# Scan, routing and feed-forward of an eight-layer kernel: transposes moved, shared-expert steps moved, two blocks joined

## The edit

Four things change. In the scan, TensorE's two transposes of the gate (`turn_gate`) come right behind those of alpha (`spread_alpha`), where a run of chunks 6 to 8 lay between; VectorE scales the gate (`gz * inv`) before it adds the bias to z. In the routing, the exponentials of the first half of the tokens are issued among the copies of the norm, all three gate and up products of the shared expert's first pass come before the mask's transposes, its first two hidden steps lie around `choose(1)` ahead of the mask, and the ten others are dealt out over `descend` by the same kind of rule. The order of the slots is made by one iota over 128 rows instead of two over 64, and the offset of the second half is taken off in the merge. Each ternary feed-forward is put into the block of its norm; its casts to `x_high` follow every fourth of the norm's copies, and the norm's turned tiles use banks of the feed-forward. Its body is otherwise the same.

```diff
 # norm_block, scalar
                         nc.scalar.activation(g.xT[:, :, t * P:(t + 1) * P], ps[t % ring][:], ACT.Copy).then_inc(stored, KD)
-                        if then and t >= behind:
+                        if then and then.logits and t >= behind:
                             then.keep_logits(act, t - behind)
+                        if then and then.quarter and t % 4 == 3:
+                            act.wait_ge(stored, (t + 1) * KD)
+                            then.quarter(act, t // 4)
 # ternary feed-forward
-def ternary_ffn_block(nc, g, layer, guT, wpT, moved, again):
+def ternary_ffn_parts(nc, g, s, guT, wpT, moved, again):
...
-        ss = s.ps("ss", [P, NU])
+    ss_bank = s.ps("ss", [P, D])
+    ss = ss_bank[:, 0:NU]
+    turns = [bank[:, 0:D].rearrange("p (k n) -> p k n", n=P) for bank in (y[0], y[1], ss_bank, gate[2])]
...
                 if j == 0:
                     pe.wait_ge(x_low, m + 1)
+                if i == 2:
+                    pe.wait_ge(x_high, rounds)
...
-                for c in range(rounds):
-                    F(xh[:, :, c * NT:(c + 1) * NT], g.xT[:, :, c * NT:(c + 1) * NT], ACT.Copy).then_inc(x_high, 1)
+    def quarter(act, c):
+        nc.scalar.activation(xh[:, :, c * NT:(c + 1) * NT], g.xT[:, :, c * NT:(c + 1) * NT], ACT.Copy).then_inc(x_high, 1)
...
-                norm_block(nc, g, layer, make=reload if again else keep)
-                ternary_ffn_block(nc, g, layer, guT, wpT, moved, again)
+                with Scope(nc, layer) as q:
+                    ffn = ternary_ffn_parts(nc, g, q, guT, wpT, moved, again)
+                    norm_block(nc, g, layer, make=reload if again else keep, then=ffn)
 # scan, tensor
                 if back:
                     spread_alpha()
-                part(range(6, 9))
-                if back:
                     turn_gate()
-                part(range(9, 12))
+                part(range(6, 12))
 # scan, vector
-                if front:
-                    dve.wait_ge(z_out, m + 1)
-                    wait(dve, gz_ready, m)
-                    V.tensor_tensor(zt[:], pZ[:], zb[:, ds((m // HB) * P, P)].unsqueeze(1).to_broadcast([P, TPB, P]),
-                                    ALU.add).then_inc(z_kept, 1)
                 if back:
                     dve.wait_ge(invc_ready, n + 1)
                     dve.wait_ge(gz_ready, n + 1)
...
                                     ALU.mult).then_inc(gn_ready, 1)
+                if front:
+                    dve.wait_ge(z_out, m + 1)
+                    wait(dve, gz_ready, m)
+                    V.tensor_tensor(zt[:], pZ[:], zb[:, ds((m // HB) * P, P)].unsqueeze(1).to_broadcast([P, TPB, P]),
+                                    ALU.add).then_inc(z_kept, 1)
 # routing, scalar: exps(act, r) holds the eight exponentials of half r
     def keep_logits(act, t):
+        if t == TILES - 4:
+            exps(act, 0)
 # routing, tensor
-        shared.gate_up(pe, 0, 0)
-        shared.gate_up(pe, 0, 1)
+        for j in range(shared.chunks):
+            shared.gate_up(pe, 0, j)
         pe.wait_ge(mask_ready, 1)
         pe.wait_ge(exp_ready, 2)
...
-        for j in range(2, shared.chunks):
-            shared.gate_up(pe, 0, j)
 # routing, vector
-        asked, done = [0], [0]
+        asked, done = [0], [2]
...
-            while done[0] * 27 < hidden_steps * asked[0] and done[0] < hidden_steps:
+            while (done[0] - 2) * 27 < (hidden_steps - 2) * asked[0] and done[0] < hidden_steps:
...
         scores(1)
+        shared.hidden(dve, 0, 0)
         choose(1)
-        dve.wait_ge(made, 4)
+        shared.hidden(dve, 0, 1)
+        dve.wait_ge(made, 3)
```

More of the change, by code:

```diff
@@ L122, in __init__ @@
         self.turns, self.gate, self.rounds, self.tiles, self.chunks = turns, gate, rounds, tiles, chunks
-class RouteParts:
-    def __init__(self, turns, sync, gpsimd, logits, keep_logits, tensor, scalar, vector):
+class StageParts:
+    def __init__(self, turns, gpsimd, tensor, scalar, vector, sync=None, logits=None, keep_logits=None, quarter=None):
+        self.quarter = quarter
         self.turns, self.sync, self.gpsimd, self.logits, self.keep_logits = turns, sync, gpsimd, logits, keep_logits
@@ L205, in _ @@
                     load(sp)
-                if then:
+                if then and then.sync:
                     then.sync(sp)
@@ L296, in _ @@
                     early.tensor(pe)
-                for t in range(TILES if then is None else TILES + behind + 2):
+                with_logits = then and then.logits
+                for t in range(TILES + behind + 2 if with_logits else TILES):
                     if t < TILES:
@@ L303, in _ @@
                         last.then_inc(turned, 1)
-                    if then and t >= behind:
+                    if with_logits and t >= behind:
                         pe.wait_ge(stored, min(t - behind + 1, TILES) * KD)
@@ L1030, in ternary_ffn_block @@
     two = range(2)
[L1031 to L1041, removed]
-        ss = s.ps("ss", [P, NU])
[L1043 to L1111, removed]
-                for c in range(rounds):
-                    F(xh[:, :, c * NT:(c + 1) * NT], g.xT[:, :, c * NT:(c + 1) * NT], ACT.Copy).then_inc(x_high, 1)
[L1114 to L1150, removed]
-                    dve.wait_ge(squared, b + 1)
-                    wait(dve, summed, m * (CH - 1) + j - 1)
-                    if j == 1:
-                        wait(dve, ss_out, m - 1)
-                    V.tensor_tensor(acc[m % 2][:], sq[(b - 1) % 3][:] if j == 1 else acc[m % 2][:], sq[b % 3][:],
-                                    ALU.add).then_inc(summed, 1)
-                for c in range(rounds):
-                    dve.wait_ge(x_high, c + 1)
-                    V.tensor_tensor(xl[:, :, c * NT:(c + 1) * NT], g.xT[:, :, c * NT:(c + 1) * NT],
-                                    xh[:, :, c * NT:(c + 1) * NT], ALU.subtract).then_inc(x_low, 1)
-                for i in range(STEPS + CH + LATE):
-                    b = i - CH - LATE
-                    if i < STEPS:
-                        dve.wait_ge(tanh_ready, i + 1)
-                        wait(dve, h_ready, i - 1)
-                        V.scalar_tensor_tensor(out=sg[i % 2][:], in0=th[i % 2][:], scalar=1.0, in1=gate[i % 3][:],
-                                               op0=ALU.add, op1=ALU.mult).then_inc(silu_ready, 1)
-                    if 1 <= i <= STEPS:
-                        low(i - 1)
-                    if i < STEPS:
-                        dve.wait_ge(up_out, i + 1)
-                        dve.wait_ge(silu_ready, i + 1)
-                        wait(dve, squared, i - 2)
-                        wait(dve, low_ready, i - 2)
-                        V.tensor_tensor(h[i % 3][:], sg[i % 2][:], up[i % 2][:], ALU.mult).then_inc(h_ready, 1)
-                    if 1 <= i <= STEPS:
-                        add_square(i - 1)
-                    if b >= 0 and b % CH == 0:
-                        n = b // CH
-                        dve.wait_ge(ss_out, n + 1)
-                        wait(dve, inv_ready, n - 1)
-                        V.tensor_scalar(ssum[n % 2][:], ss[:], 1.0 / H_FF, 4 * EPS_F32, ALU.mult, ALU.add).then_inc(ssum_ready, 1)
-                    if b >= 0 and b % 2 == 1:
-                        n, u = b // CH, b % CH // 2
-                        xt = g.x[:, n * NU + u, :]
-                        dve.wait_ge(inv_ready, n + 1)
-                        dve.wait_ge(y_half, b + 1)
-                        V.scalar_tensor_tensor(out=xt, in0=y[u % 2][:], scalar=inv[n % 2][:, u:u + 1],
-                                               in1=xt, op0=ALU.mult, op1=ALU.add).then_inc(y_added, 1)
-                dve.wait_ge(y_added, TILES)
@@ new lines, in ternary_ffn_parts @@
+    xh, xl = s.sb("x_high", [P, KD, TOKENS], F32R), s.sb("x_low", [P, KD, TOKENS], F32R)
+    hh = [s.sb(f"h_high{i}", [P, CH, NT], F32R) for i in two]
+    hl = [s.sb(f"h_low{i}", [P, CH, NT], F32R) for i in two]
+    th, sg = ([s.sb(f"{n}{i}", [P, NT]) for i in two] for n in ("tanh", "silu"))
+    h, sq = ([s.sb(f"{n}{i}", [P, NT]) for i in range(3)] for n in ("h", "h_square"))
+    acc = [s.sb(f"square_sum{i}", [P, NT]) for i in two]
+    ssum, inv = ([s.sb(f"{n}{i}", [P, NU]) for i in two] for n in ("ssum", "inv"))
@@ new lines, in ternary_ffn_parts @@
+    gate = [s.ps(f"gate{i}", [P, NT]) for i in range(3)]
+    up = [s.ps(f"up{i}", [P, NT]) for i in two]
+    y = [s.ps(f"y{i}", [P, D]) for i in two]
+    ss_bank = s.ps("ss", [P, D])
+    ss = ss_bank[:, 0:NU]
+    (x_high, x_low, gate_out, up_out, tanh_ready, silu_ready, h_ready, high_ready, squared, low_ready, summed, ss_out,
+     ssum_ready, inv_ready, y_half, y_added) = (s.sem(n) for n in (
+         "x_high_ready", "x_low_ready", "gate_out", "up_out", "tanh_ready", "silu_ready", "h_ready", "high_ready", "squared",
+         "low_ready", "summed", "ss_out", "ssum_ready", "inv_ready", "y_half", "y_added"))
```

(158 more changed lines are left out.)

## The computation

```python
x = x + attn_a(ln(x))
x = x + ternary_ffn(ln(x))      # changed
x = x + state_space(ln(x))      # changed
x = x + ternary_ffn(ln(x))      # changed
x = x + small_attn(ln(x))
x = x + moe(ln(x))              # changed
x = x + gqa(ln(x))
x = x + moe(ln(x))              # changed

def ternary_ffn(x):             # weights quantised to three values per group of 64
    gate, up = split(x @ Wgu.T)
    return rms_norm(silu(gate) * up) @ Wp.T

def state_space(x):             # 24 heads in 12 pairs; xin, z from one projection, conv and silu on xin
    B, C = normalised parts of (xin @ Wx.T)
    h_t = alpha_t * h_(t-1) + (1 - alpha_t) * B_t * xin_t;  y_t = C_t . h_t
    return (y * silu(z)) @ Wout.T

def moe(x):                     # 64 experts, top 6, at most 128 tokens for an expert, earliest first
    scores = softmax(x @ Wgate.T);  idx = top_k(scores, 6)
    routed = for each expert: its tokens through silu(x w1) * (x w3) @ w2, weighted by the score
    shared = silu(x @ sw1.T) * (x @ sw3.T) @ sw2.T
    return routed + shared
```

## The kernel as it stood

| | |
|---|---|
| median of three runs | 4260.29 us |
| the profiled execution, its own time | 4260.11 us |
| its span in the profile | 4258.3 us |
| TensorE (PE) busy, matmuls | 3772.8 us, 89% |
| VectorE (DVE) busy | 2591.2 us, 61% |
| ScalarE (ACT) busy | 1503.8 us, 35% |
| GpSimd (POOL) busy | 1033.7 us, 24% |
| mean granted TensorE clock, share of full speed | 0.95 |
| TensorE busy, 1380 to 2090 us (scan, first half) | 692.25 of 710 us, clock 0.98 |
| TensorE busy, 2100 to 2815 us (second half) | 689.29 of 715 us, clock 0.97 |

### Its profile

The page is one execution under the profiler, slowest core; times in us unless marked ns, Lnnn a source line. Parts: engine busy times, 40 slices in busy tenths (PEclk is TensorE's granted clock), DMA queues, the critical chain, the costliest instruction groups (busy, mean ns, idle before and its releaser), DMA issues. The chain is left out here.

```text
span 4258.3 us, 74353 instructions
## 1 busy us (share of the span) xinstructions
PE 3772.8 (89%) x25994; PEld 3213.9 (75%) x25994; DVE 2591.2 (61%) x5742; ACT 1503.8 (35%) x4512; POOL 1033.7 (24%) x1679
## 2 busy tenths in 40 slices
PE   6999999998377999999799999978788499997885
PEld 5888888887363999999389999967555389996554
DVE  6777777776778555555855555576543455556532
ACT  3434444443545222222522222244222244443221
POOL 1111111110020333333033333311037400000275
PEclk9999999999698999999899999989999799999998
DMA  2000000000101011111111111010359500001597
GB/s 63 9 10 10 10 10 9 10 5 1 59 3 56 23 34 34 34 34 34 45 36 35 34 34 34 24 41 11 124 159 257 143 1 1 1 1 61 172 249 171
DMA packets 148717, 221.90 MB, mean 52 GB/s; under 512 B 26153, under 2 KB 102633, under 8 KB 147706
## 3 DMA queue, kind: packets, MB, share of 16 engines
q1 hardware_dynamic: 123322, 174.72, 12.9%
q0 software_dynamic: 25152, 44.06, 5.3%
HBM read 182.22 MB, written 36.50 MB: 51 GB/s over the span
## 5 line engine op out<-in xcount | busy, mean ns | idle before, releaser
L1623 PE MATMUL ssm_pBC<-ssm_x_inner_high,ssm_w_bc_high 128*128 128x256 f32 x2304 | 683.7, 297 | 12.9 <-DVE ssm_w_bc_low L1786 12.9
L1623 PE MATMUL ssm_pBC<-ssm_x_inner_low,ssm_w_bc_high 128*128 128x256 f32 x2304 | 640.4, 278 | 0.0
L1623 PE MATMUL ssm_pBC<-ssm_x_inner_high,ssm_w_bc_low 128*128 128x256 f32 x2304 | 639.2, 277 | 0.0
L1623 PEld LDWEIGHTS ssm_pBC<-ssm_x_inner_high,ssm_w_bc_high 128*128 128x128 f32 x2304 | 435.3, 189 | 21.0 <-issue 9.8
L1623 PEld LDWEIGHTS ssm_pBC<-ssm_x_inner_low,ssm_w_bc_high 128*128 128x128 f32 x2304 | 436.2, 189 | 2.4
L1623 PEld LDWEIGHTS ssm_pBC<-ssm_x_inner_high,ssm_w_bc_low 128*128 128x128 f32 x2304 | 434.8, 189 | 0.0
L902 POOL TENSOR_TENSOR attn_a_oss_eps<-attn_a_oss,attn_a_eps_o 128x4 f32<-128x4 f32 x64 | 13.4, 209 | 874.1 <-ACT attn_a_on L807 874.1
L2472 POOL DMA_INDIRECT x_rows<-moe_exp_out,moe_token_of_slot x128 | 203.1, 1586 | 69.9 <-issue 33.5
L2463 POOL DMA_INDIRECT moe_exp_xe<-xn_rows,moe_token_of_slot x128 | 133.5, 1043 | 235.9 <-POOLq L102 197.5
L2499 PE MATMUL moe_exp_H<-moe_w,moe_exp_xeT 128*128 128x352 f32 x512 | 182.1, 480 | 1.1 <-issue 1.1
L1753 ACT ACTIVATE ssm_q<-ssm_q 128x4 f32<-128x4 f32 x96 | 19.8, 206 | 437.0 <-POOL ssm_q L1596 437.0
(11 more groups left out here) (528 smaller groups left out, 11688.9 us busy)
## 6 DMA issues: line engine op xcount, KB each, us to landing
moe_w<-in_w13T SPq DMA_DIRECT2D x128, 352.0 KB, 4.2
ssm_w_bc<-in_xw_bc SPq DMA_DIRECT2D x52, 640.0 KB, 5.1
moe_w<-in_w2T SPq DMA_DIRECT2D x128, 192.0 KB, 5.0
attn_a_w_stage<-in_w_qkvg SPq DMA_DIRECT2D x56, 128.0 KB, 2.1
ssm_w_bc<-in_xw_bc SPq DMA_DIRECT2D x26, 256.0 KB, 5.7
xn_rows<-moe_first_xn SPq DMA_DIRECT2D x2, 2560.0 KB, 9.7
x_rows<-all_x SPq DMA_DIRECT2D x2, 2048.0 KB, 9.1
x_rows<-moe_first_shared_kept SPq DMA_DIRECT2D x8, 512.0 KB, 2.8
```

What stands on the lines that cost most here:

```text
L1623: last = mm(pBC[q][:, h, :], ws[w_part][:, k, h, :], xm[x_part][:, k, ds((m % HB) * SEQ, SEQ)], start=(k + h + w_part + x_part == 0), stop ...
```

## Measured

Change in run time: -0.63%.

The kernel after took 4235.67 us, the median of 4 runs (4229.97 to 4237.25), beside 4261.28 us for the kernel before (4 runs, 4259.52 to 4264.11): a ratio of 0.9937, 95% interval 0.992 to 0.9954. That is 25.6 us less by the medians. The profiled execution has a span of 4234.9 us, where that of before had 4258.3 us.

A forecast was written before the change was run, and what follows sets the result against it. The prediction took TensorE to bound the scan and set the routing's pace after the first projection. Savings of 15 us (routings), 6 (scan) and 2 (feed-forwards) summed to 23 us, giving 4237 us, range 4227 to 4249.

The forecast's parts named there:

- 15 us in the two routings: Routing: earlier hidden steps, gate products and exponentials save about 7.5 us in each of two routings, 15 us in all.
- 6 in the scan: Scan: joining the gate's and alpha's transposes saves 0.05 to 0.09 us in each of 96 rounds, 6 us in all.
- 2 in the feed-forwards: Two feed-forwards: the 3.94 us wait for the first product shrinks by about 2 us; 1 us gained each, 2 in all.
- bound by TensorE: Scan: TensorE sets the length, so a saving in its stream shortens the scan; 6 us in all.
- the change of kind: Scan: TensorE's switch between transposes and products; one fewer per round saves 0.05 to 0.09 us.
- the condition under which the transposes find their input ready: Scan: VectorE's scaling of the gate fits in its wait for z, so the transposes find it ready; no separate size.
- the early exponentials pay for the two hidden steps: Routing, ahead of the mask: two hidden steps add 2.8 us; early exponentials give it back from VectorE's 7.83 us wait.
- TensorE's stream and the end of the search would move up by about 7 us: Routing search: third hidden step ends 2.6 us in instead of 10.0, so stream, search end and last store come 7 us earlier.
- The risk named: Scan: reordered gate transposes wait every round, 0.4 us times 96, 38 us against 17 gained, 4281 us; chance of slower 0.03.

## Review

### Why the prediction was right

The forecast was 4237 us, from 15 us in the two routings, 6 in the scan and 2 in the feed-forwards, and 4235.67 us was measured. The total is right; two of its terms were off in opposite directions, 15 us against 11.6 and 6 against 11.6, and one mechanism was missed. That the sum came so close is in part luck.

The main cause of the measured 25.6 us is two things of about equal size: the scan, 11.6 us shorter (1437.9 to 1426.3), and the two routings, 5.3 and 6.3 us shorter. The feed-forwards give 3.3, and stretches that the change does not touch came out 3.1 us longer.

**The scan: bound by TensorE, right; where its gain would come from, mostly missed.** The prediction counted only the joining of the gate's transposes with alpha's, 0.05 to 0.09 us in each of 96 rounds. It took them from the 0.20 us that the first product behind the gate's transposes takes to the next, where later ones follow at 0.11. That reading left out the step in front: two products and two transposes in a row take 0.45 us there, 0.11 each, so the change of kind costs next to nothing, and an ordinary round got only 0.03 us shorter (13.65 to 13.63). The larger part lies in the 22 rounds at which the weights of the next pair come in, which fell from 14.10 to 13.76 us. There VectorE's part in splitting the new weights (1.49 us) ended too late for TensorE's first product, whose weight load waited for it 22 times, 8.6 us in all. VectorE's scaling of the gate (0.42 us), moved into the wait for z (135.9 us in 94 times before), lets everything behind it start 0.3 us earlier. That edit alone, in the kernel before, brought the long rounds to 13.82 us, left the ordinary ones at 13.65, shortened the scan from its first turning of x to its last by 6.6 us and took 4251.15 us beside 4258.83. The prediction saw that this operation fits into the wait for z, but took it only as the condition under which the transposes find their input ready. It read one ordinary round and no round at a change of weights, and the wait was in the list of waits.

The joined transposes add 4.2 us over the same stretch (1410.3 to 1406.2 us), against the 6 forecast, and only about 2.0 of them in the ordinary rounds. At the scan's very end comes 1.3 us more (17.5 to 16.2 us from the last turning of x to the next norm): the 5.6 us behind that turning stood at a granted clock of 1.00 after and of 0.78 before, with the same products in the same order. It is 1.00 in every kernel here with joined transposes and 0.77 to 0.81 in every one without, so it comes with them; how is not shown. Together the three parts make 12.1 us, by TensorE's first product for z; by VectorE's first bias of z, which stood 0.5 us later behind that product before, the scan is 11.6 us shorter.

**The routing: the mechanism right, one term too large.** The prediction had the early exponentials pay for the two hidden steps moved ahead of the search, and the search itself shorten by about 7 us. The first is right: VectorE forms the mask 35.85 us behind the norm in both kernels, and with the steps put back and the exponentials left early, 33.26 us behind it. What the prediction did not see is that TensorE's gap ahead of the mask's transposes shrinks with it: these took 1.97 us at a granted clock of 0.50 behind 4.62 us of idling, and 1.09 us at 1.00 behind 0.98 us (behind 1.76 us with the exponentials alone), so the search starts 0.9 us earlier. The term that came out too large is the second, that TensorE's stream and the end of the search would move up by about 7 us: the search got shorter by 4.4 us (67.42 to 63.03). TensorE has nothing to do between the mask's transposes and the first projection, 3.94 us, and in that time the granted clock fell to 0.50 (1.2 GHz); the projection's six products took 2.93 us instead of 1.56, and the first hidden step of the second pass (VectorE's silu and product for a part of the shared expert) came 10.4 us into the search. With eight needless products put into that gap the clock stayed at 1.00, that step came at 8.25 us, and the search took 60.8 us in both routings, 6.6 less than before. So 2.2 of the missing 2.6 us are the low clock. In the kernel with the gap filled the first hidden step of the second pass ended 7.5 us earlier in the search than before and the last one 6.6. The kernel before also had a slow stretch (0.60), under a gate product behind which TensorE waited for VectorE anyway, and no wait of VectorE's third hidden step stands behind it. That was not so in every execution: with the feed-forwards alone joined, the third hidden step of the second routing waited 0.45 us for ScalarE behind such a stretch, and the search took 67.95 us instead of 67.4.

With the steps put back, the second routing took 107.3 us, hardly less than before (107.6), because its search ran at a lower clock for longer (69.8 us, where the first had 67.6). How the gain divides between exponentials and steps is thus shown for the first routing only. The slot order made by one iota was not tested alone; VectorE waits for it in neither kernel.

The Trainium skill, in "TensorE: Matmul & The Clock Gate", section "HAM oscillation — how this bites in real kernels", tells of this pattern: bursts of products parted by waits for data, after each of which the engine has been throttled again and the next burst starts cold. The trace agrees, with 0.50 behind a gap of 3.94 us and 1.00 where the gap was filled. Here the wait was for VectorE and not for a DMA.

**The feed-forwards: right in kind, too small in size.** The forecast was 1 us each. From its norm to the next, the first got 1.8 us shorter and the second 3.1 (120.1 to 117.0 us). Of this the layer behind lost 1.6 us again ahead of its first scores, which leaves 1.5; with the feed-forwards alone joined it lost only 0.1. The second one's first product starts 3.1 us earlier after its norm, VectorE's first silu 2.1 us earlier. ScalarE has the same sixteen copies and four casts to do before its first tanh, and VectorE all four subtractions before its first silu. Joined alone, the two took 4253.01 us beside 4258.83, a ratio of 0.9988 (0.9978 to 0.9998).

**The risk named, that the moved transposes wait for the gate in every round, did not come.** In one round of the kernel after, VectorE's scaling of the gate starts 1.6 us ahead of the bias of z (1527.85 and 1529.43), and the list of waits has none of those transposes for it.

What stays open: some stretches that no edit touches differ by several microseconds from one execution to another. Over the six profiled executions of this case the experts behind the first routing took 236.6 to 242.3 us, those behind the second 240.8 to 247.7, and the first attention ended at 1130.9 to 1136.0 us. With ratios known to 0.1 to 0.2 per cent, a single term of this change is told by the stages of the traces and not by the total.

### What to carry to other kernels

Before a loop's gain is summed as rounds times a saving, list the lengths of all its rounds: the ones at a change of weights can be bound by another engine than the rest, and an operation moved into that engine's idle time pays just there. Before a long step behind a change of kind is counted as a cost, add up the whole group from the last step ahead of it: here the long step followed a short one. When a reorder brings a burst of products forward, ask what TensorE does right before it: a gap that cost nothing where it was can put the first products of the critical stream at half clock. Here a few needless products in the gap bought that back.

### What the runs showed of the hardware

- A gap of 3.94 us in TensorE's work lowered the granted clock from 1.00 to 0.50; the next six products took 2.93 us instead of 1.56, and the four behind them 2.75 instead of 1.88. Filled with 3.62 us of products on the idle engine, a gap of 0.48 us was left and the clock stayed at 1.00.
- Eight transposes took 1.97 us behind a gap of 4.62 us (granted clock 0.50) and 1.09 us behind gaps of 0.98 us and, with the hidden steps put back, 1.76 us (1.00 for both).
- The same program's slow stretch can differ in length between two of its stages: in the kernel with the hidden steps put back, the search took 67.58 us in the first routing and 69.76 us in the second.
- Between products that follow each other at 0.11 us, the first behind transposes takes 0.20 us to the next, but it starts early: two products and two transposes in a row took 0.45 us. Leaving one such change out of each round was worth only 0.03 us in an ordinary round.
